# First addition of chunk 1's y: the chain read from SBUF by VectorE, in place of ScalarE's copy of it into PSUM

## What was changed

ScalarE's `take_chain` goes. VectorE's addition of state 11 waits for the chain itself, reads it from SBUF with the state's slot and writes the sum into `ps_y`. `y_added` now counts five steps, not six, and the waits on it are one lower.

```diff
-          "split_down 0": 7.15, "split_down 1": 8.45, "split_down 2": 8.7, "take_chain": 8.8, "split_hi 6": 8.9,
...
+          "split_down 0": 7.15, "split_down 1": 8.45, "split_down 2": 8.7, "split_hi 6": 8.9, "split_hi 7": 9.8,
...
-            def take_chain():
-                act.wait_ge(ln_done[2], 1)
-                act.wait_ge(chained, CHAIN)
-                fn(ps_y[:, :], chain[:, :], ACT.Copy).then_inc(y_added, 1)
-
...
-                    if name == "take_chain":
-                        take_chain()
...
-                dve.wait_ge(*((y_added, 1 + NS - CHAIN) if c else (y_summed, steps(NS - 1))))
+                dve.wait_ge(*((y_added, NS - CHAIN) if c else (y_summed, steps(NS - 1))))
...
                 dve.wait_ge(read_out, steps(NS + n))
-                dve.wait_ge(y_added, n - CHAIN + 1)
-                tt(ps_y[:, :], ps_y[:, :], slot(NS + n), ALU.add).then_inc(y_added, 1)
+                if n == CHAIN:
+                    dve.wait_ge(ln_done[2], 1)
+                    dve.wait_ge(chained, CHAIN)
+                else:
+                    dve.wait_ge(y_added, n - CHAIN)
+                tt(ps_y[:, :], chain[:, :] if n == CHAIN else ps_y[:, :], slot(NS + n), ALU.add).then_inc(y_added, 1)
...
-                        pool.wait_ge(y_added, before - NS - CHAIN + 2)
+                        pool.wait_ge(y_added, before - NS - CHAIN + 1)
```

More of the change, by code:

```diff
@@ L48 @@
           "bring 12": 4.5, "bring 13": 5.15, "split_hi 5": 5.45, "bring 14": 6.45, "bring 15": 6.8,
-          "split_down 0": 7.15, "split_down 1": 8.45, "split_down 2": 8.7, "take_chain": 8.8, "split_hi 6": 8.9,
-          "split_hi 7": 9.8, "turned_h": 12.45, "relu 0": 12.8, "relu 1": 13.15, "split_down 3": 13.733,
-          "split_down 4": 13.867, "relu 2": 14.1, "relu 3": 14.2, "high_x": 15.8, "split_down 5": 17.15,
-          "take_sum": 17.45, "split_down 6": 22.15, "split_down 7": 23.8}
[1 row of a table added]
+          "turned_h": 12.45, "relu 0": 12.8, "relu 1": 13.15, "split_down 3": 13.733, "split_down 4": 13.867,
+          "relu 2": 14.1, "relu 3": 14.2, "high_x": 15.8, "split_down 5": 17.15, "take_sum": 17.45,
+          "split_down 6": 22.15, "split_down 7": 23.8}
 POOL_AT = {"add_bias": -96.55, "w 1": -95.85, "w 2": -95.55, "w 3": -94.2, "w 4": -83.2, "w 5": -79.85,
```

## The program it belongs to

```python
x = L0_attn_x                                   # (16, 256, 128)
# a Mamba layer with 16 states, inner width 256, then a small FFN
h = dA_t * h + dBx_t                            # the scan, for every state n
y = sum over n of h[n] * C_t[n]
y = (y + D * xc) * silu(z)
x1 = x + y @ out_proj_w.T
x2 = x1 + relu(layernorm(x1) @ ffn_w1.T + ffn_b1) @ ffn_w2.T + ffn_b2
x = layernorm(x + x2)
# 8 experts, each run on every token, and summed
for wg, wu, wd in zip(Wg, Wu, Wd):              # (128, 512), (128, 512), (512, 128)
    acc += (silu(x @ wg) * (x @ wu)) @ wd
x = layernorm(x + acc)
```

## Where the time went without the edit

| | before |
|---|---|
| median of 3 runs (lowest to highest) | 149.13 us (148.6 to 149.38) |
| the profiled execution: its own time | 148.64 us |
| the profiled execution: span of the slowest core | 146.9 us (cores: 145.6 to 146.9) |
| TensorE matmul busy | 137.2 us, 93% |
| VectorE busy | 111.1 us, 76% |
| ScalarE busy | 100.9 us, 69% |
| GpSimd busy | 90.9 us, 62% |

### Profiler output for the unedited kernel

How to read it: one execution, slowest core, us unless ns; L and a number is a source line. 1 busy time by engine, 2 the same in 40 slices (tenths; PEclk the granted TensorE clock), 3 DMA queues, 4 the chain that set the end, 5 groups by cost and what they waited for, 6 DMA issues and landing times.

```text
span 146.9 us, 2814 instructions; the slowest of 8 cores (145.6 to 146.9 us)
## 1 busy us (share of the span) xinstructions
PE 137.2 (93%) x943; PEld 118.6 (81%) x943; DVE 111.1 (76%) x201; ACT 100.9 (69%) x196; POOL 90.9 (62%) x82
## 2 busy tenths in 40 slices
PE   7996888999989999999999999999899999999980
PEld 5675757654546989899999999989699999999970
DVE  1466799999997988999999999621666556875642
ACT  5767999999999999984466872073456557465410
POOL 4340399999999999999999999607103006300011
PEclk9999999999999999999999999999999999999999
DMA  3891345765724999700120000000000000001001
GB/s 109 190 286 70 117 111 155 225 158 74 223 74 141 253 303 301 201 19 4 54 91 0 7 0 0 0 4 0 0 0 0 4 0 0 0 5 37 0 0 40
DMA packets 11523, 11.96 MB, mean 81 GB/s; under 512 B 1229, under 2 KB 7413, under 8 KB 11509
## 3 DMA queue, kind: packets, MB, share of 16 engines
q1 hardware_dynamic: 11221, 11.69, 28.4%
q10 hardware_dynamic: 288, 0.09, 0.3%
HBM read 11.45 MB, written 0.33 MB: 80 GB/s over the span
## 4 chain that ended last, share of the span: by engine, by line
PE 72%; DVE 11%; issue 8%; ACT 6%; POOL 0%; POOLq 0%; DVEq 0%; ACTq 0%
PE ps_f L509 8%; PE ps_d L467 7%; PE ps_d L471 7%; PE ps_d L468 7%; PE ps_f L350 5%; PE ps_y L350 4%; DVE slots L945 4%; ACT ps_d L683 4%; PE ps_c L471 4%; PE ps_c L467 4%; PE ps_c L468 3%; PE ps_f L505 3%; DVE slots L954 3%; PE ps_f L507 3%; PE ps_f L506 3%
## 5 line engine op out<-in xcount | busy, mean ns | idle before, releaser
L1149 POOL TENSOR_TENSOR slots<-u,b_rep 128x512 f32<-128x512 f32 x31 | 38.9, 1282 | 8.5 <-DVE b_rep L938 8.1
L945 DVE TENSOR_TENSOR_SCAN slots<-ps_d,slots 128x512 f32<-128x512 f32 (+1 forms) x33 | 38.0, 1176 | 0.5 <-ACT ps_d L683 0.4
L467 PE MATMUL ps_d<-x_hi,w_lo 128*128 128x256 f32 x84 | 25.2, 300 | 0.6 <-ACT x_hi L726 0.6
L1180 POOL TENSOR_TENSOR wd_lo<-w_down,wd_hi 128x512 fp32r<-128x512 f32 x8 | 10.7, 1345 | 21.4 <-ACT wd_hi L736 21.4
L742 ACT ACTIVATE sg<-ps_d 128x512 f32<-128x512 f32 x21 | 12.6, 598 | 16.5 <-PE ps_d L471 16.3
L471 PE MATMUL ps_d<-x_lo,w_hi 128*128 128x256 f32 x84 | 23.4, 279 | 0.0
L468 PE MATMUL ps_d<-x_hi,w_hi 128*128 128x256 f32 x84 | 23.3, 278 | 0.0
L954 DVE TENSOR_TENSOR slots<-slots,ps_c 128x512 f32<-128x512 f32 x31 | 19.9, 668 | 0.9 <-PE ps_c L401 0.9
L1012 DVE TENSOR_TENSOR hm<-sg,ps_d 128x512 f32<-128x512 f32 x21 | 14.2, 678 | 7.3 <-ACT sg L742 7.3
L1174 POOL TENSOR_TENSOR w_lo<-w_stage,w_hi 128x1024 fp32r<-128x1024 f32 x8 | 19.1, 2383 | 0.1
L467 PEld LDWEIGHTS ps_d<-x_hi,w_lo 128*128 128x128 f32 x84 | 15.8, 188 | 1.1 <-issue 0.8
(11 more groups left out here) (181 smaller groups left out, 325.8 us busy)
## 6 DMA issues: line engine op xcount, KB each, us to landing
b_rep<-bc_dram SPq DMA_DIRECT2D x14, 256.0 KB, 5.6
w_stage<-wg SPq DMA_DIRECT2D x8, 256.0 KB, 4.9
w_stage<-wu SPq DMA_DIRECT2D x8, 256.0 KB, 6.4
w_down<-wd SPq DMA_DIRECT2D x8, 256.0 KB, 7.2
w_sb<-w SPq DMA_DIRECT2D x2, 256.0 KB, 5.6
xf<-x SPq DMA_DIRECT2D x2, 128.0 KB, 3.4
win_sb<-win SPq DMA_DIRECT2D x1, 256.0 KB, 4.2
wout_sb<-wout SPq DMA_DIRECT2D x1, 128.0 KB, 4.2
```

What stands on the lines that cost most here:

```text
L467: mm(dst[:, tile(i)], w_lo[:, e, part, f], x_hi[:, c, :], start=True, stop=False)
L945: nc.vector.tensor_tensor_scan(slot(g)[:, at], decay(g)[:, at], slot(g)[:, at], 0.0, ALU.mult, ALU.add).then_inc(scanned, 1)
L1149: tt(both(slot(g)), both(u[:, c, :]), twice(b_rep[:, q % B_RING, tile(g % 2)]), ALU.mult).then_inc(w_ready, 1)
```

## Timing with the edit

Change in run time: +7.4%.

The changed kernel takes 160.09 us (median of 4 runs), against 148.99 us for the kernel before beside it (4 runs): a ratio of 1.0742, 95% interval 1.0716 to 1.0768. That is 11.1 us slower, where 149.1 us, 148.4 to 149.8, was forecast. One of the four runs of the changed kernel, 167.13 us with one die at a clock of 0.82, is in the median but not in the ratio.

A forecast was written before the change was run, and what follows sets the result against it. The prediction took TensorE, busy 13.00 of 13.00 us from 84 to 97 us, as the bound. It summed 149.13 - 0 (copy removed) + 0.02 (operand moved) to some 149.1 us, range 148.4 to 149.8.

The forecast's parts named there:

- The price of the two SBUF operands: VectorE's first addition: reading both operands from SBUF costs at most 0.02 us more, judged by a 685 ns subtraction.
- The named way to slower: The addition, beside GpSimd's weight subtractions, takes twice its time, 0.7 us more: 149.7 us; slower by over 0.5%: chance 0.1.
- The copy taken from ScalarE: Removing ScalarE's 0.59 us copy at 83.51 starts its later work up to half a microsecond sooner, ending no TensorE wait.
- The addition was not waiting for the copy or the chain: VectorE's addition at 84.27 us follows its scan; copy ended at 84.10, chain 1.55 us before the addition: gain 0.
- TensorE's slack behind VectorE: Before chunk 1's output projection at 91.03 us VectorE has little slack; a longer addition would make TensorE stand there.

## Afterwards

### Why the prediction was wrong

The main cause: VectorE's addition, given two operands in SBUF, stood for 9.70 us in place of 0.67 while GpSimd ran six subtractions that read SBUF, one straight after the other, and TensorE stopped for 8.8 us behind it. The kernel went from 148.99 to 160.09 us.

- **The price of the two SBUF operands.** The prediction took it from VectorE's subtraction for the low part of hm, 685 ns with both operands in SBUF, and allowed 0.02 us more. This is the step that failed: the term measured 9.03 us. That row is right, but in its stretch, from 106 to 142 us, GpSimd is idle for the most part (5.05 us busy of 36). The addition runs where GpSimd is busy without a break (10.20 of 13 us from 84 to 97, and every moment until about 94). With GpSimd made to stand still until the addition was done, the same addition took 0.67 us; with one GpSimd subtraction left in its way, 1.37 us; with all six, 9.70.
- **The named way to slower.** The prediction saw that the addition and GpSimd's weight subtractions would both read SBUF, and priced it at twice the addition's time, 0.7 us, and 149.7 us in all. The mechanism was there, with a chance of 0.1 for anything slower by over 0.5%, and the size was wrong by more than ten times; no row stood behind the 0.7 us. It is what one GpSimd instruction costs: with just one in the way, the addition stood 0.70 us longer and the kernel took 149.63 us.
- **The copy taken from ScalarE.** The prediction held that nothing behind the copy ends a wait of TensorE. In the kernel before TensorE waits for nothing from 84 to 97 us, and yet this step failed too. With the copy kept and only the operand moved to SBUF, the high part of expert 6's weights was ready no more than 0.20 us before GpSimd's subtraction ended, the addition got in, and the kernel took 149.19 us (one run). Without the copy the weights are ready 0.51 to 0.66 us ahead, and GpSimd goes straight on. With the copy kept, but the weights made ready 2.6 us ahead, the kernel took 159.66 us; in the same order with the operand in PSUM, 148.76 us. So the loss needs both: the operand in SBUF, and weights that are ready early, as they are once the copy is gone. A filler activation of the copy's size on ScalarE, and nothing else added to the changed kernel, gave 150.69 us beside 150.67 for the kernel before on that chip. This shows that no copy into PSUM is needed; TensorE's lower clock there (0.81 at that point) had made ScalarE so late that by estimate the gap would have been open without the filler too.
- **The addition was not waiting for the copy or the chain.** This step held. The copy ended 0.17 us before the addition started, and the chain was ready 1.55 us before; with GpSimd made to stand still until the addition was done, the changed kernel (151.31 us) and the kernel before (150.84 us) agree within their intervals.
- **TensorE's slack behind VectorE.** The prediction looked for the loss at the output projection, at 91.03 us. The addition struck earlier: the product for hm stands next in VectorE's order, and TensorE's next pair had started at 85.67 us, 0.14 us after the product before it ended (84.85 + 0.68 = 85.53). There was almost no slack, so nearly all of the 9.0 us came through.
- **The clock.** Not in the sum at all. TensorE had been idle for 8.8 us; when it started again, it ran for about 5.6 us at a mean granted clock of 0.54, which is 1.2 GHz for nearly all of that stretch. Its work up to the output projection took 7.71 us in place of 5.36: 2.35 us of the 11.1.

"SBUF — State Buffer" in the Trainium skill says, in its section "Who interferes with whom", that a DVE instruction with two SBUF inputs contends with a GpSimd instruction that reads SBUF. By that rule, the trace agrees: 0.67 us with GpSimd still, 9.70 us without, and 0.68 us with one operand in PSUM beside an equally busy GpSimd. The section "Summary: rules for kernel authors" of the same page of the Trainium skill has the second one to issue blocked until the first finishes. With one subtraction in the way that is what was measured, 1.37 us. In the changed kernel it is not: the first subtraction finished about 0.9 us after the addition had started, and the addition went on standing for five more. There the measurement decides.

What stays open is how the addition is passed over between two GpSimd instructions, and how long a break it needs. It lost with the next GpSimd instruction ready 0.51 us or more ahead, and won with it ready 0.20 us ahead or less; nothing in between was run. In the run with the copy kept in its place, most cores show no open gap between GpSimd's two instructions, so the deciding moment is shorter than they resolve.

### What to carry to other kernels

Before giving VectorE a second operand in SBUF, look at what GpSimd does in that very stretch, not at the same form's mean elsewhere: beside a GpSimd that goes from one ready instruction to the next, all reading SBUF, the price was the whole train of its instructions, and an operand in PSUM avoided it. The duration of GpSimd's own instructions where the two engines meet is an early sign (1.45 to 1.48 us in place of 1.27 in the kernel before). An instruction that looks useless on an engine with time to spare can hold back another engine's next operand, and so make the break that a third one lives on. Ask of each instruction that is removed what will be ready sooner. Where such an addition must be made, place a GpSimd wait right ahead of the train or after its first instruction, and see in the trace that TensorE does not wait for it: here the earlier place cost 2.4 us over the kernel before, and the later one 0.7 us by the medians (ratio 1.0066).

### What the runs showed of the hardware

- An addition on VectorE with two SBUF operands can be passed over by several GpSimd instructions in a row, 9.56 to 9.70 us here on all eight cores, in two kernels, though it takes 0.67 us alone. It ends 0.55 to 0.57 us after the last of them. GpSimd is not slowed by it (2.4 us for a subtraction of 128x1024).
- The loser can be either one: where the addition got in, GpSimd's next subtraction took 2.85 in place of 2.4 us. In the kernel before, a GpSimd subtraction of 128x512 that started during a VectorE instruction with two SBUF operands took 1.45 to 1.48 us in place of 1.27.
- VectorE counts as busy for the whole of it. A share of busy time shows such a stall as work; the duration of the one instruction gives it away.
- After 8.8 us without a matmul, TensorE ran at the lower clock, 1.2 GHz, for nearly all of the next 5.6 us (mean 0.54). Where it waited only 1.5 us at this place (the changed kernel with GpSimd paused before its weights), the granted clock of the next stretches stayed at 1.00.
